# An attention step reordered: a sequence ends inside its step, ScalarE empties the state banks, the gate product is folded into 128 columns

**Profile.** The page is one execution under the profiler, slowest core; times in us unless marked ns, Lnnn a source line. Parts: engine busy times, 40 slices in busy tenths (PEclk is TensorE's granted clock), DMA queues, the critical chain, the costliest instruction groups (busy, mean ns, idle before and its releaser), DMA issues.

```text
span 551.4 us, 11775 instructions
## 1 busy us (share of the span) xinstructions
PE 498.4 (90%) x4520; PEld 394.3 (72%) x4520; DVE 374.7 (68%) x1020; ACT 328.1 (59%) x615; POOL 173.8 (32%) x241
## 2 busy tenths in 40 slices
PE   8599989998999999988798989898989869999995
PEld 6558867876787778766476767676767658888884
DVE  6986988696859783735768686767778674544433
ACT  4878878677875789545454545454544434555541
POOL 3511630223022020002435445353527254344311
PEclk9889999999999999989899999898999899999998
DMA  8500000000003000013212122111223000000101
GB/s 307 161 1 1 1 0 1 1 2 1 1 1 138 1 1 0 2 27 121 79 42 74 43 73 57 58 59 58 65 60 85 22 0 3 20 21 21 38 20 38
DMA packets 23736, 23.45 MB, mean 43 GB/s; under 512 B 3488, under 2 KB 22432, under 8 KB 23552
## 3 DMA queue, kind: packets, MB, share of 16 engines
q1 hardware_dynamic: 22624, 22.16, 13.2%
q10 hardware_dynamic: 1056, 0.52, 0.3%
HBM read 20.33 MB, written 2.34 MB: 41 GB/s over the span
## 4 chain that ended last, share of the span: by engine, by line
PE 30%; DVE 12%; DMA 5%; ACT 3%; issue 3%; SPq 2%; DVEq 0%; ACTq 0%
PE bank L2045 6%; DVE att_grown L1456 6%; PE bank L168 4%; DVE att_state L1458 3%; PE bank L170 3%; PE bank L169 3%; DMA att_prob<-cut_rows 3%; PE bank L1961 3%; PE bank L1974 2%; PE bank L1986 2%; DMA cut_rows<-att_cut 1%; SPq L1722 1%; PE bank L2037 1%; PE bank L1998 1%; ACT att_qT L1792 1%
## 5 line engine op out<-in xcount | busy, mean ns | idle before, releaser
L1069 PE MATMUL bank<-ffn_g_hi,w_hi 128*128 128x512 f32 x288 | 116.7, 405 | 0.1
L1070 PE MATMUL bank<-ffn_g_lo,w_hi 128*128 128x512 f32 x288 | 114.0, 396 | 0.0
L610 DVE TENSOR_TENSOR ffn_g_lo<-ffn_full,ffn_g_hi 128x512 fp32r<-128x512 f32 x96 | 67.0, 698 | 27.2 <-ACT ffn_full L856 25.8
L1069 PEld LDWEIGHTS bank<-ffn_g_hi,w_hi 128*128 128x128 f32 x288 | 54.3, 188 | 13.8 <-issue 1.7
L1070 PEld LDWEIGHTS bank<-ffn_g_lo,w_hi 128*128 128x128 f32 x288 | 54.3, 189 | 11.7
L1819 ACT COPY att_qT<-bank 128x512 f32<-128x512 f32 x64 | 37.1, 584 | 38.4 <-PE bank L170 35.0
L1626 POOL TENSOR_TENSOR att_vw<-att_v,att_prob 128x128 f32<-128x128 f32 x64 | 26.5, 423 | 100.1 <-DVE att_prob L1431 100.1
L856 ACT ACTIVATE ffn_full<-bank,cols 128x512 f32<-128x512 f32 x64 | 44.3, 697 | 20.8 <-PE bank L1070 14.5
L1431 DVE TENSOR_TENSOR_SCAN att_prob<-att_prob,bank 128x512 f32<-128x512 f32 x32 | 38.8, 1213 | 25.5 <-DMA att_prob<-cut_rows 25.4
L1617 POOL TENSOR_TENSOR h_lo<-h_full,h_hi 128x512 fp32r<-128x512 f32 x14 | 18.0, 1287 | 65.1 <-ACT h_hi L250 65.1
L1961 PE MATMUL bank<-att_qT,h_full 128*64 128x256 f32 x256 | 34.7, 392 | 3.2 <-DVE att_prob L1442 3.2
(11 more groups left out here) (228 smaller groups left out, 1202.8 us busy)
## 6 DMA issues: line engine op xcount, KB each, us to landing
att_prob<-cut_rows SPq DMA_DIRECT2D x64, 128.0 KB, 3.1
att_wide<-cum_rows SPq DMA_DIRECT2D x64, 56.0 KB, 2.0
out<-att_vw SPq DMA_DIRECT2D x7, 256.0 KB, 2.3
x<-in_x SPq DMA_DIRECT2D x3, 512.0 KB, 11.6
w_raw<-in_w_all SPq DMA_DIRECT2D x1, 1152.0 KB, 8.8
w_raw<-in_w_all SPq DMA_DIRECT2D x1, 768.0 KB, 10.0
v_raw<-in_v_all SPq DMA_DIRECT2D x1, 576.0 KB, 5.8
x<-in_x ACTq DMA_DIRECT2D x2, 256.0 KB, 3.5
```

The source lines that it names most:

```text
L610: dve.tensor_tensor(lo, full[j % 4][:, :], hi.bitcast(F32), ALU.subtract).then_inc(low, 1)
L1069: pe.matmul(acc, w[0], x[0], start=start, stop=False)
L1070: return pe.matmul(acc, w[0], x[1], start=False, stop=stop)
```

**Timings so far.**

| what | value |
|---|---|
| median of 3 runs | 561.21 us (558.73 to 561.51) |
| profiled execution, its own time | 553.36 us |
| its span in the trace | 551.4 us |
| PE, DVE, ACT, POOL busy | 90%, 68%, 59%, 32% of the span |
| mean granted TensorE clock | 0.969 |

**Reference program.**

```python
q = (x @ Wq).reshape(B, S, H, DK)
k = (x @ Wk).reshape(B, S, H, DK) * DK ** (-0.5)
v = (x @ Wv).reshape(B, S, H, DV)
alpha = jax.nn.sigmoid((x @ Wg + bg) / GATE_NORM)

def step(state, inp):
    qt, kt, vt, at = inp
    state = at[..., None, None] * state + kt[..., None] * vt[:, :, None, :]
    return state, jnp.einsum('bhk,bhkv->bhv', qt, state)
...
return out * jax.nn.sigmoid(x @ Wog) @ Wo
```

**Change tried.** The ring of bank uses, and with it the order of every engine, is rewritten. Step b now holds all of `inside` and `cross` of sequence b; only `output` of b-1 remains behind. Six of eight queries, the chunk totals and the flipped tokens of b+1 are made in step b, the other two queries at the start of the step b+1. ScalarE copies the four state banks to SBUF (`keep_states`) and VectorE's chain adds in place there; `add(b-1)` stands inside the chain. `cross` is split by head group. `clear_stack`, `join`, `gate`, `normalise`, `moments` and `flip_in` move to other places of the step. The gate product becomes four products of 32 output rows by 128 tokens, one below the other in one bank, in place of three split products by 512; its scan is 128 wide; its rows go to DRAM in four pieces each, in place of two and one.

```diff
 dve states(b):
-                    for m in range(LATE):
-                        new = state[s][:, m, :]
-                        ps = bank("state", b, STATE_BANK[m])[:, STATE_SLOT[m] * HV:(STATE_SLOT[m] + 1) * HV]
-                        dve.wait_ge(ring_mm, full("state", b, STATE_BANK[m]))
-                        if m == 0:
-                            dve.wait_ge(total_ready, b + 1)
-                            dve.tensor_copy(new, ps).then_inc(state_ready, 1)
-                            continue
-                        dve.wait_ge(state_ready, LATE * b + m)
+                    dve.wait_ge(total_ready, b + 1)
+                    dve.wait_ge(fresh_ready, 4 * b + 4)
+                    for m in range(1, LATE):
+                        if m > 1:
+                            dve.wait_ge(state_ready, LINKS * b + m - 1)
                         dve.tensor_tensor(by_head(grown[:, :]), by_head(state[s][:, m - 1, :]), over(total[s][:, m, :], 2, [P, NH, DV]), ALU.mult).then_inc(grown_ready, 1)
-                        dve.wait_ge(grown_ready, (LATE - 1) * b + m)
-                        dve.tensor_tensor(new, grown[:, :], ps, ALU.add).then_inc(state_ready, 1)
+                        dve.wait_ge(grown_ready, LINKS * b + m)
+                        dve.tensor_tensor(state[s][:, m, :], grown[:, :], state[s][:, m, :], ALU.add).then_inc(state_ready, 1)
+                        if m == 3 and b:
+                            add(b - 1)
 act:
+                def keep_states(b):
+                    for q in range(4):
+                        act.wait_ge(ring_mm, full("state", b, q))
+                        n = 1 if q == 2 else 2
+                        src = bank("state", b, q)[:, 0:n * HV].rearrange("p (m n) -> p m n", n=HV)
+                        act.copy(state[b % 2][:, STATE_CHUNKS[q], :], src).then_inc(fresh_ready, 1)
 dve, one step b:
+                    weigh(b, 0)
+                    weigh(b, 1)
+                    scan(b, 2)
+                    scan(b, 3)
+                    if n:
+                        cumulate(b + 1)
+                    moments(b + 2)
+                    weigh(b, 2)
+                    weigh(b, 3)
+                    if not n:
+                        route(0, 0)
+                    states(b)
+                    if n:
+                        scan(b + 1, 0)
+                        scan(b + 1, 1)
+                    across(b)
 pe, the gate product and one step b:
-                    split_mm(pe, ps[:, :], (r["v_hi"][:, GT:GT + P], r["v_lo"][:, GT:GT + P]), hh(b), True, True).then_inc(ring_mm, 1)
+                    for t in range(T):
+                        mm = pe.matmul(ps[t * GLO:(t + 1) * GLO, 0:P], r["wg"][:, :], hT[b % 2][:, t * P:(t + 1) * P], start=True, stop=True)
+                    mm.then_inc(ring_mm, 1)
...
+                    score(b, 0)
+                    score(b, 1)
+                    if n:
+                        alpha(b + 1)
+                    for k in range(AHEAD, NH):
+                        query(b, k)
+                    out_gates(b)
+                    if n:
+                        values(b + 1)
+                    else:
+                        down(0)
+                    states(b)
+                    score(b, 2)
+                    score(b, 3)
+                    inside(b, 0)
+                    if b:
+                        output(b - 1)
+                    if n:
+                        for k in range(AHEAD):
+                            query(b + 1, k)
+                    else:
+                        flip_ranks(0, 0)
+                        for m in range(KH):
+                            layer1(0, m)
+                    inside(b, 1)
+                    cross(b, 0)
+                    if n:
+                        totals(b + 1)
+                    flip_in(b + 2)
+                    if n:
+                        keep_tokens(b + 1)
+                    cross(b, 1)
 sync, gate rows to DRAM:
-                    for u in range(2):
-                        sp.dma_start(r["cut_rows"][b, :, u, :].rearrange("h (t n) -> h t n", n=C), half_of(cut[b % 2][0:NH, :], u)).then_inc(cut_saved, 16)
+                    for t in range(T):
+                        sp.dma_start(r["cut_rows"][b, :, :, t * C:(t + 1) * C], by_chunk(cut[b % 2][gate_rows(t), :])).then_inc(cut_saved, 16)
...
+                    for t in range(T):
+                        sp.dma_start(r["cum_rows"][b, :, t * P:(t + 1) * P], cum[b % 2][gate_rows(t), :]).then_inc(cum_saved, 16)
```

More of the change, by code:

```diff
@@ L49 @@
 WCOLS = 5632
-VO, F1, GT = 0, 512, 1024
-VCOLS = 1024 + 128
+VO, F1 = 0, 512
+VCOLS = 1024
 C_IDENT = 0
@@ L1186, in attention_lora @@
     LEAD = 2
+    AHEAD = 6
     PAIRS = NH // 2
@@ L1190, in attention_lora @@
     STATE_SLOT = (0, 0, 1, 1, 0, 0, 1)
-    STATE_FREE = (3, 4, 6, 7)
+    STATE_CHUNKS = (slice(0, 3, 2), slice(1, 4, 2), slice(5, 6), slice(4, 7, 2))
+    LINKS = LATE - 1
     with ExitStack() as ctx:
@@ L1270, in step_uses @@
             n, p = b + 1 < B, b > 0
[L1271 to L1294, removed]
+            uses = [("score", b, 0), ("score", b, 1)] + [("alpha", b + 1, 0)] * n
+            uses += [("q", b, k) for k in range(AHEAD, NH)] + [("og", b, 0), ("og", b, 1)]
+            uses += [("v", b + 1, 0), ("v", b + 1, 1)] * n
+            uses += [("state", b, q) for q in range(4)] + [("score", b, 2), ("score", b, 3), ("inside", b, 0), ("inside", b, 1)]
+            uses += [("y", b - 1, 0)] * p
+            if n:
+                uses += [("q", b + 1, k) for k in range(AHEAD)] + [("inside", b, 2), ("inside", b, 3), ("cross", b, 0)]
+                uses += [("total", b + 1, 0), ("flip", b + 2, 0), ("htok", b + 1, 0), ("cross", b, 1)]
+            else:
+                uses.append(("ranks", 0, 0))
             return uses
         def lora_uses():
-            hid_home, early_home = [2, 3], [6, 7]
+            hid_home, early_home = [2, 3], [4, 5]
             def hidden(b):
@@ L1321, in turn @@
                 return uses
-            uses = [(("flip", B + 1, 0), 0)] + hidden(0) + [(("inside", LAST, 2), 0), (("inside", LAST, 3), 2), (("cross", LAST, 0), 6), (("cross", LAST, 1), 7), (("down", 1, 0), 1)]
+            uses = hidden(0) + [(("inside", LAST, 2), 2), (("inside", LAST, 3), 3), (("cross", LAST, 0), 6), (("flip", B + 1, 0), 0), (("cross", LAST, 1), 7), (("down", 1, 0), 1)]
             uses += ends(0) + [(("ranks", 1, 0), 0)]
@@ L1327, in lora_uses @@
             return uses + [(("ranks", LAST, 1), hid_home[B % 2]), (("ranks", LAST, 3), hid_home[(B + 1) % 2])]
-        ATT_USES = [("alpha", 0, 0), ("v", 0, 0), ("v", 0, 1)] + [("q", 0, k) for k in range(NH)]
+        ATT_USES = [("alpha", 0, 0), ("v", 0, 0), ("v", 0, 1)] + [("q", 0, k) for k in range(AHEAD)] + [("total", 0, 0), ("htok", 0, 0)]
         for b in range(B):
@@ L1332, in attention_lora @@
         USES = [(use, n % RING) for n, use in enumerate(ATT_USES)]
-        USES.insert(ATT_USES.index(("inside", LAST, 0)), (("down", 0, 0), RING))
+        USES.insert(ATT_USES.index(("state", LAST, 0)), (("down", 0, 0), RING))
         USES += lora_uses()
@@ L1361, in __call__ @@
                         "htok": (htok_ready, b + 1), "total": (total_ready, b + 1),
-                        "inside": (inner_ready, 4 * b + k + 1), "state": (state_ready, LATE * b + (STATE_FREE[k] if what == "state" else 0)),
+                        "inside": (inner_ready, 4 * b + k + 1), "state": (fresh_ready, 4 * b + k + 1),
                         "cross": (outer_ready, 2 * b + k + 1), "y": (added, b + 1),
@@ L1417, in cumulate @@
                     if b >= 2:
-                        dve.wait_ge(cum_saved, 16 * (b - 1))
+                        dve.wait_ge(cum_saved, 16 * T * (b - 1))
                     dve.tensor_tensor_scan(cum[s][:, :], cut[s][:, :], start[:, :], 0.0, ALU.mult, ALU.add).then_inc(cum_ready, 1)
                     dve.wait_ge(cum_ready, b + 1)
-                    last = by_chunk(cum[s][:, :])[:, :, C - 1:C]
-                    dve.tensor_tensor(ends[s][:, :, :], last.broadcast_to([P, NC, NH]), over(r["eye8"][:, :], 1, [P, NC, NH]), ALU.mult).then_inc(ends_ready, 1)
+                    last = over(by_chunk(cum[s][:, :])[:, :, C - 1:C], 1, [P, T, 2, NH])
+                    own = over(r["ident"][:, :].rearrange("p (t n) -> p t n", n=GLO)[:, :, 0:NH], 2, [P, T, 2, NH])
+                    dve.tensor_tensor(ends[s][:, :, :].rearrange("p (t u) n -> p t u n", u=2), last, own, ALU.mult).then_inc(ends_ready, 1)
                 def scan(b, j):
@@ L1559, in _ @@
                 for b in range(B):
[L1560 to L1579, removed]
+                    n = b + 1 < B
+                    weigh(b, 0)
[14 more added lines that the diff above has]
+                    across(b)
                 moments(B + 2)
-                add(LAST - 1)
                 route(1, 0)
-                across(LAST)
                 for b in range(1, B):
@@ L1665, in finish @@
```

(171 more changed lines are left out.)

34 lines of the change are left out of this document (19 added, 15 removed).

**Estimate beforehand.** TensorE, stalled each attention step by banks on VectorE's chain, bounds the kernel; VectorE becomes the new limit. Seven steps save 7 x 3.2 = 22 us, the last gives back 2: 561 - 20 = 541 us, range 530 to 554.

**After the run.** Run time went down by 5.3%.

| what | before | after |
|---|---|---|
| median | 559.97 us (556.26 to 561.51) | 529.14 us (528.53 to 531.74) |
| ratio | | 0.9471, 95% interval 0.9422 to 0.9520 |
| profiled execution, its own time | 553.36 us | 528.53 us |
| its span in the trace | 551.4 us | 526.4 us |
| PE, DVE, ACT, POOL busy | 90%, 68%, 59%, 32% | 93%, 67%, 65%, 32% |

A forecast was written before the change was run, and what follows sets the result against it.

The forecast's parts named there:

- What bounds the steps: Attention steps: TensorE sets the end, with a hole in every 26.0 us step from banks freed by VectorE's chain of states.
- a slow clock behind it: After TensorE's wait in a step: clock 0.62 over 4.5 us, costing up to 1.7 us, 1.2 as the mean.
- this hole: TensorE's wait in each attention step for a bank the chain's last links free: up to 2.7 us, 15.1 in all.
- about as dear: Gate product: cost stays about the same; its scan leaves VectorE nearly 1 us a step.
- The new step: Attention step after the change: about 22 us of TensorE plus 0.8 us of stall, 22.8 us, saving 3.2 us each.
- the new limit: VectorE in each step: six links of 0.9 to 1.0 us, an addition, two scans and cross weighting; 0.8 us stall.
- no TensorE bank hangs on the chain: Attention steps: ScalarE empties the state banks, so TensorE need not wait for VectorE's chain of states.
- The way to be slower: VectorE's chain: ten of twelve SBUF operations at 1.27 us, not 0.42; step 27.5 us, time 572 us; slower 0.05 overall.
- The end: Last attention step: cross weighting now ahead of the second routing gives back 2 us.

**Why the prediction was right in kind and too small in size.**

The prediction said 541 us, 530 to 554, faster; measured were 529.1 us, just under the lower end.

- **What bounds the steps.** It said that TensorE sets the end and stands once in each step because banks hang on VectorE's chain of states, with a slow clock behind it. The traces bear this out: before, six steps took 154.6 us, with TensorE idle for 17.1 us and a mean clock of 0.96; after, 128.6 us, with 2.5 us idle and a clock of 0.99.
- **The main cause of the gain** is that this hole is closed: a step falls from 25.8 to 21.4 us, six steps give 26.0 us, and the traced span falls by 25.0 us. No part that was tried by itself closes it. In the old order, with ScalarE's copies alone, the kernel took 558.1 us (ratio 1.0014), because another bank hung on the addition to x behind the same chain. With the addition moved into the chain as well it took 540.6 us, and the first scores' weighting was next. The old order with everything else of the change took 553.4 us. The new order without the copies took 598.0 us. The new order with its gate product made to wait for the low half of the tokens took 549.0 us. Only together do they leave TensorE next to nothing to wait for. The parts' shares depend on what they are added to and can't be summed.
- **The gate product** was said to stay "about as dear", and this is the step that failed. The kernel splits the tokens into a high and a low half for its products, and GpSimd makes the low half. The new gate product reads the tokens in full precision, so it need not wait for that half, which ends 2.8 us after TensorE has come to the product. That wait alone, put back, costs 20 us (549.0 against 529.1). The prediction put this at nothing: it did not look at where GpSimd's work lies in the new order. The product's own time fell too, to 0.36 us of TensorE's chain from 0.70 to 0.80 us at full clock.
- **The new step** was sized at 22.8 us: 22 of TensorE's work and 0.8 of stall behind VectorE, called the new limit. Measured were 21.4 us by the mean of six, 21.0 busy and 0.4 idle, and most of the idle time is one wait of 2.1 us. VectorE did not become the limit: TensorE was busy for 126.0 of the 128.6 us. A step saves 4.3 us in place of 3.2. The gate product's own time is about 0.4 us of the work that was counted too high; the rest was not broken down. (The prediction counted seven steps; the trace lets six be cut out, and the rest of the span hardly changed.)
- **Luck.** That the time came out near the range is in part luck. About 20 of the 31 us hang on the early start of the gate product, which the prediction left out; without it the new order took 549.0 us, 8 us above the forecast.
- **The copies.** It said that with the banks emptied by ScalarE "no TensorE bank hangs on the chain". In the old order this was wrong: what VectorE does behind the chain holds banks too, as the 2.8 us wait for the addition to x showed. In the new order, with the addition inside the chain, no wait for the chain was left between 245 and 400 us of the trace.
- **The medians** moved 6 us more than the traces. The time of the kernel before goes with its granted clock: in one set of its runs 562.3 us at 0.951 and 554.6 us at 0.966. The trace that the steps were read from took 553.4 us, and the saving was taken off a median of 561.2. What its other runs lose more was not traced, so these 6 us are left unexplained beyond that.
- **The way to be slower** that it named, chain operations of 1.3 us where both operands lie in SBUF, did not come: the 84 operations of the seven chains from 245 to 410 us all took 0.41 to 0.43 us. GpSimd ran nothing from 326.2 to 333.6 us, while one of these chains ran from 326.3 to 332.3; it stood 7.4 us for VectorE's scan behind the chain. With the copies and the addition in the old order, one addition of a link took 1.40 us, from 322.84, while GpSimd made the low half from 322.50 for 1.46 us. The Trainium skill, SBUF — State Buffer, section "SBUF: two separate sides", says that a VectorE operation with two SBUF inputs and a GpSimd operation that reads SBUF lock one another out for a whole instruction; this pair agrees with it. In the kernel before two multiplications of a chain were about as long (1.27 and 1.45 us in one step, 0.42 elsewhere), in five of the six steps, which made the chain there some 1.9 us longer (an estimate from these lengths). So a part of the old hole may have come from GpSimd's work beside the chain; no run moved that work alone.
- **The end** of the attention was to give back 2 us; outside the six steps 1.0 us was lost.

**What to carry to other kernels.**

When a chain on one engine holds buffers, follow the ring past the first wait: list each buffer that anything behind the chain releases, since freeing the first one moved the hole to the next and gained nothing here (558.1 us), while copies, addition, order and early gate product together gained 31. Before an operation is moved earlier, look up when each of its inputs is ready at the new place; reading the full-precision tokens in place of their split was worth 20 us, and the narrower product too little to tell. And a part that pays in one order can cost in another: the new gate product, with its scan and its four small row transfers, cost about 13 us in the old order (553.4 against 540.6 us) and was worth some 20 in the new one.

**What the runs showed of the hardware.**

- The granted clock made a wait dearer or not. With one wait of 1.6 us a step the two steps looked at ran at 1.00; with one of about 1.8 us two ran at 1.00 and a third, with a second wait of 1.1 us, at 0.93; with one of 2.7 or 2.8 us most ran at 0.91 to 0.96 and some at 0.99 or 1.00. With two waits a step, of 3.2 and 2.3 us by the mean, six steps ran at 0.87. There the clock was 0.50, its lower level, 1.2 GHz, in one stretch of 3.2 us, which began 1.0 us after a wait of 2.6 us.
- Saving the gate rows in four transfers of 4 KB took the queue 2.85 us to issue, 0.71 us each; in two of 8 KB 0.63 us, 0.32 us each. One transfer of half the bytes took over twice as long to issue; why was not tried. The four transfers of 4 KB for the scanned rows took 1.50 us in the kernel after, 0.37 us each, so the bytes alone do not set it.
- The Trainium skill, Perfetto Trace Analysis, section "Optimization Strategy", says that a gap that repeats on the engine that should be saturated can mean too little SBUF or PSUM. Here a gap of 2.7 us repeated in five steps looked at, and it closed with the same seven banks in the ring, by who releases them and when (TensorE idle for 17.1 us of six steps before, 2.5 us after).
